# A four-layer graph network: 24 of 100 node units leave the row pass and run inside the first convolution

## What was changed

The row pass now takes node units 0 to 75 and the 25 source units. Node units 76 to 99 run in a new function, first_convolution, one in each turn, between the convolution's own steps. There the convolution keeps its four PSUM banks, and the row units have the other four: one set in place of two. The end rows of the row pass get four buffers in place of two, and the store of a chunk is issued behind the gathers of the next one as before. New semaphores serve both. Parts of the diff that only replace `u % 2` and `1 - b` by the same index modulo `self.sets` are left out, and so are helpers of the new function (loads, gathers, weighting, products, turning, sums) that do what those of `convolution` do.

```diff
 SRC_BUFS = 6
+MAIN_NODES, CONV_NODES = 76, 24
 OUT_BUFS = 3
+ENDS_PER_UNIT, END_BUFS = 2, 4
...
-        convolution(k, "conv1", k.s[2], None, k.d[2], None, "L2_gnn_W1", "b_conv1", k.dh)
+        first_convolution(k, MAIN_NODES, CONV_NODES)
...
-        self.psT = [ctx.enter_context(k.nc.psum_tensor(f"{tag}_psT{b}", [D, CH], F32)) for b in (0, 1)]
-        self.psO = [[ctx.enter_context(k.nc.psum_tensor(f"{tag}_psO{b}{n}", [D, CH], F32)) for n in range(3)] for b in (0, 1)]
+        self.psT = [ctx.enter_context(k.nc.psum_tensor(f"{tag}_psT{b}", [D, CH], F32)) for b in range(sets)]
+        self.psO = [[ctx.enter_context(k.nc.psum_tensor(f"{tag}_psO{b}{n}", [D, CH], F32)) for n in range(3)] for b in range(sets)]
...
-            elif u > 1:
-                pe.wait_ge(s["hT_ready"], 2 * (u - 1))
-                pe.wait_ge(s["mixT_kept"], u - 2) if u > 2 else None
+            elif u >= self.sets:
+                pe.wait_ge(s["hT_ready"], 2 * (u - self.sets + 1))
+                if u > self.sets:
+                    pe.wait_ge(s["mixT_kept"], u - self.sets)
             for t in range(UT // 2):
-                last = pe.transpose(self.psT[b][:, t * P:(t + 1) * P], self.x1[0:P, b, h * (UT // 2) + t], self.k.c["identity"][0:P, 0:P])
+                last = pe.transpose(self.psT[u % self.sets][:, t * P:(t + 1) * P], self.x1[0:P, b, h * (UT // 2) + t], self.k.c["identity"][0:P, 0:P])
...
-            if u > 1:
-                pe.wait_ge(s["out_ready"], 3 * (u - 2) + n + 1)
+            if u >= self.sets:
+                pe.wait_ge(s["out_ready"], 3 * (u - self.sets) + n + 1)
...
-        rows = RowPass(k, s, ctx, "rows")
-        ends = ctx.enter_context(nc.sbuf_tensor("rows_ends", [D, 2, T, D], F32))
+    with stage(nc, "rows", ["index"] + RowPass.SINGLE, RowPass.PAIRED, max(OUT_BUFS, END_BUFS)) as s, ExitStack() as ctx:
+        rows = RowPass(k, s, ctx, "rows", 0, MAIN_NODES, k.slots // (UT * D), 2)
+        ends = ctx.enter_context(nc.sbuf_tensor("rows_ends", [D, END_BUFS, T, D], F32))
...
+        def ends_of(u):
+            at = [min(max(v, 0) * ENDS_PER_UNIT // 2, 2 * per_end) for v in (u, u + 1)]
+            return range(*at)
         def gathers_before(g):
-            return 16 * T * (g // 2 + 1)
+            return 16 * T * (g // END_BUFS + 1)
...
-                    pool.wait_ge(s["gathered"][g % 2], gathers_before(g))
-                    to, done = (k.s[0], s["stored_s0"]) if g < per_end else (k.d[0], s["stored_d0"])
-                    pool.dma_start(chunk(to, g % per_end), ends[:, g % 2]).then_inc(done[g % 2], 16)
-            def gather(g):
-                if not 0 <= g < 2 * per_end:
-                    return
-                ix = k.src_ix if g < per_end else k.dst_ix
-                b, n = g % 2, g % per_end
-                if g == 0:
-                    pool.wait_ge(s["index"], 32)
-                elif g > 1:
-                    done = s["stored_s0"] if g - 2 < per_end else s["stored_d0"]
-                    pool.wait_ge(done[b], 16 * ((g - 2) % per_end // 2 + 1))
-                for t in range(T):
-                    pool.indirect_dma_start(out=ends[:, b, t], out_offset=None, in_=k.args["x"],
-                                            in_offset=bass.IndirectOffsetOnAxis(ap=ix[:, n * T + t:n * T + t + 1], axis=0),
-                                            bounds_check=k.n_nodes - 1, oob_is_err=False).then_inc(s["gathered"][b], 16)
+                    pool.wait_ge(s["gathered"][g % END_BUFS], gathers_before(g))
+                    to = k.s[0] if g < per_end else k.d[0]
+                    pool.dma_start(chunk(to, g % per_end), ends[:, g % END_BUFS]).then_inc(s["stored_ends"][g % END_BUFS], 16)
+            def gather(u):
+                for g in ends_of(u):
+                    ix = k.src_ix if g < per_end else k.dst_ix
+                    b, n = g % END_BUFS, g % per_end
+                    if g == 0:
+                        pool.wait_ge(s["index"], 32)
+                    elif g >= END_BUFS:
+                        pool.wait_ge(s["stored_ends"][b], 16 * (g // END_BUFS))
+                    for t in range(T):
+                        pool.indirect_dma_start(out=ends[:, b, t], out_offset=None, in_=k.args["x"],
+                                                in_offset=bass.IndirectOffsetOnAxis(ap=ix[:, n * T + t:n * T + t + 1], axis=0),
+                                                bounds_check=k.n_nodes - 1, oob_is_err=False).then_inc(s["gathered"][b], 16)
+                    store_ends(g - 1)
+                    if g == 2 * per_end - 1:
+                        store_ends(g)
...
+def first_convolution(k, first_unit, units):
+    nc, c = k.nc, k.c
+    pairs = k.pairs
+    tag, own, table, weight, bias, out = "conv1", k.s[2], k.d[2], "L2_gnn_W1", "b_conv1", k.dh
+    single = ["start", "weighted_ready", "rowsT_ready", "sum_ready", "product_ready", "h_ready"]
+    with stage(nc, tag, single, ["loaded_s", "loaded_d", "gathered", "stored"], SRC_BUFS) as s, \
+            stage(nc, tag + "_rows", RowPass.SINGLE, RowPass.PAIRED, OUT_BUFS) as rs, ExitStack() as ctx:
+        rows = RowPass(k, rs, ctx, tag + "_rows", first_unit, units, 0, 1)
...
+        def all_turns(turn):
+            def pair(t):
+                return Pair(t // 2, t % 2) if 0 <= t < pairs else None
+            for t in range(-4, max(pairs + 1, units + 1)):
+                turn(t, *(pair(t + ahead) for ahead in (3, 1, 0, -1)))
...
+        @block.sync
+        def _(sp):
...
+            def turn(u, early, gathering, front, back):
+                load_src(early, front, 0)
+                store(back, 0)
+                rows.load(sp, u + 4)
+                load_dst(gathering, 0)
+                rows.store(sp, u - 1)
+                store(back, 1)
+                load_dst(gathering, 1)
+                load_src(early, front, 1)
+            all_turns(turn)
...
+        @block.scalar
+        def _(act):
...
+            def turn(u, early, gathering, front, back):
+                rows.act_keep_turned(act, u, 0)
+                weigh(front, 0)
+                rows.act_root2(act, u - 1)
+                rows.act_relu(act, u, 0)
+                weigh(front, 1)
+                rows.act_keep_turned(act, u, 1)
+                rows.act_root3(act, u - 1)
+                rows.act_scale(act, u + 1, 0)
+                rows.act_relu(act, u, 1)
+                rows.act_scale(act, u + 1, 1)
+                rows.act_root1(act, u + 2)
+                rows.act_square(act, u, 0)
+                rows.act_square(act, u, 1)
+                rows.act_square(act, u, 2)
+                rows.act_dots(act, u)
+                rows.act_rootz(act, u)
+            all_turns(turn)
+        @block.tensor
+        def _(pe):
...
+            def turn(u, early, gathering, front, back):
+                rows.pe_out(pe, u - 1, 2)
+                rows.pe_turn_rows(pe, u, 0)
+                product(back, 0)
+                rows.pe_hidden(pe, u, 0)
+                turn_weighted(front, 0)
+                rows.pe_turn_rows(pe, u, 1)
+                product(back, 1)
+                rows.pe_hidden(pe, u, 1)
+                turn_weighted(front, 1)
+                rows.pe_turn_mix(pe, u - 1)
+                rows.pe_mix(pe, u - 1, 0)
+                rows.pe_mix(pe, u - 1, 1)
+                rows.pe_mix(pe, u - 1, 2)
+                rows.pe_out(pe, u, 0)
+                rows.pe_out(pe, u, 1)
+            all_turns(turn)
+        @block.vector
+        def _(dve):
...
+            def turn(u, early, gathering, front, back):
+                rows.dve_inverse1(dve, u + 1)
+                scan(front, 0)
+                added(back, 0)
+                rows.dve_stats(dve, u + 2)
+                rows.dve_keep_mix(dve, u - 1)
+                rows.dve_gain(dve, u - 1)
+                rows.dve_out(dve, u - 1, 0)
+                rows.dve_variance(dve, u + 2)
+                rows.dve_out(dve, u - 1, 1)
+                rows.dve_out(dve, u - 1, 2)
+                added(back, 1)
+                rows.dve_bias(dve, u + 3)
+                rows.dve_rows(dve, u + 3)
+                scan(front, 1)
+                rows.dve_second(dve, u)
+                rows.dve_third(dve, u)
+            all_turns(turn)
```

More of the change, by code:

```diff
@@ L668, with __init__ @@
               "shift_ready", "x2_ready"]
[L669 to L675, removed]
+    PAIRED = ["loaded", "stored_out", "stored_x1", "gathered", "stored_ends", "stored_x2"]
+    def __init__(self, k, s, ctx, tag, first, nodes, sources, sets):
+        self.k, self.s, self.sets = k, s, sets
+        self.first, self.nodes, self.sources = first, nodes, sources
+        self.units = nodes + sources
         P = D
@@ L679, in sb @@
             return ctx.enter_context(k.nc.sbuf_tensor(f"{tag}_{name}", shape, F32))
-        self.x2 = sb("x2", [D, 2, UT, D])
+        self.x2 = sb("x2", [D, 2, UT, D]) if sources else None
```

(143 more changed lines are left out.)

## The program it belongs to

```python
def reference(x, src, dst, edge_weight, ...):
    x = _layernorm(x + L0(x, edge_index, ...))   # relu(attention sum @ Wp.T + bp + h)
    x = _layernorm(x + L1(x, edge_index, ...))   # relu((h + neigh) @ W1 + b1) @ W2 + b2
    x = _layernorm(x + L2(x, edge_weight, ...))  # two graph convolutions, below
    x = _layernorm(x + L3(x, edge_index_t, ...)) # elu(attention sum + bias)
    return x

def _graph_conv(h, e_weight, src, dst, W, b, out_norm, in_norm):
    feat_src = h * out_norm[:, None]
    msg = feat_src[src] * e_weight[:, None]
    agg = jax.ops.segment_sum(msg, dst, num_segments=h.shape[0])
    agg = agg * in_norm[:, None]
    return jax.nn.relu(agg @ W + b)
```

## The kernel as it stood

| stretch of the trace | what runs | PE busy | DVE | ACT | POOL | clock | DMA share |
|---|---|---|---|---|---|---|---|
| 500 to 1000 us | row pass, 8.9 us a node unit | 486.29 us | 413.05 | 427.77 | 214.74 | 0.97 | 0.48 |
| 1180 to 1200 us | row pass, last source units | 19.23 us | 8.89 | 13.54 | 11.01 | 1.00 | 0.71 |
| 1220 to 1240 us | row pass, last end rows alone | 1.89 us | 2.29 | 0.00 | 6.60 | 0.50 | 0.41 |
| 1260 to 1280 us | graph and scores | 17.30 us | 19.56 | 1.79 | 0.00 | 1.00 | 0.47 |
| 1900 to 2000 us | edge MLP | 84.32 us | 64.92 | 46.52 | 78.36 | 0.95 | 0.43 |
| 2180 to 2200 us | first convolution begins | 2.63 us | 2.37 | 2.55 | 11.05 | 0.50 | 0.46 |
| 2300 to 2400 us | first convolution | 85.14 us | 37.83 | 24.27 | 76.70 | 0.57 | 0.56 |
| 2440 to 2460 us | first convolution ends | 18.57 us | 6.85 | 2.56 | 5.48 | 0.50 | 0.28 |

### Profiler output for the unedited kernel

One profiled execution on the slowest core, in us unless ns is written; L12 is line 12 of the kernel. 1 busy time (PEld: TensorE's weight loads), 2 busy tenths in 40 slices (PEclk: granted clock), 3 DMA queues, 4 the chain that ended last, 5 costly groups with the idle time before them and its releaser, 6 DMA issues. The chain is left out here.

```text
span 3461.3 us, 51940 instructions
## 1 busy us (share of the span) xinstructions
PE 2832.7 (82%) x13893; PEld 1981.6 (57%) x13893; DVE 2321.0 (67%) x6671; ACT 1826.6 (53%) x6260; POOL 1773.5 (51%) x1708
## 2 busy tenths in 40 slices
PE   4999999999999958884976889689788779934983
PEld 3777777776767635552544556355455569933552
DVE  5888888888888669996974667333477700067883
ACT  4888888888888600002863445222254523312874
POOL 3444444444444510005767776577577567711776
PEclk9999999999999979996988999655555566755555
DMA  3444444444488744433863443455467555502541
GB/s 101 156 153 156 155 156 156 157 155 156 169 250 263 226 113 129 127 115 93 226 186 108 120 122 108 133 158 167 135 193 201 151 147 161 163 26 78 154 148 55
DMA packets 730158, 512.91 MB, mean 148 GB/s; under 512 B 53272, under 2 KB 681473, under 8 KB 729796
## 3 DMA queue, kind: packets, MB, share of 16 engines
q1 hardware_dynamic: 663494, 420.96, 39.3%
q0 software_dynamic: 59200, 75.80, 8.1%
q10 hardware_dynamic: 7200, 13.14, 1.2%
HBM read 355.40 MB, written 196.98 MB: 160 GB/s over the span
## 5 line engine op out<-in xcount | busy, mean ns | idle before, releaser
L1043 POOL DMA_INDIRECT rows_ends<-in_x,src_ix x200 | 238.9, 1194 | 387.0 <-DMA s<-rows_ends 307.7
L1385 POOL DMA_INDIRECT found<-node_table,src_ix x200 | 202.3, 1011 | 408.2 <-SPq L1109 338.4
L864 PE MATMUL rows_psO<-row_out,rows_x1T 128*125 128x130 f32 (+1 forms) x2000 | 405.6, 286 | 2.1 <-DVE rows_out L989 1.4
L865 PE MATMUL rows_psO<-hidden_out,rows_hT 128*125 128x130 f32 (+1 forms) x2000 | 401.5, 284 | 0.0
L1043 POOL DMA_INDIRECT rows_ends<-in_x,dst_ix x200 | 215.0, 1075 | 306.9 <-DMA d<-rows_ends 241.8
L864 PEld LDWEIGHTS rows_psO<-row_out,rows_x1T 128*125 128x125 f32 (+1 forms) x2000 | 327.3, 199 | 62.5 <-issue 61.1
L865 PEld LDWEIGHTS rows_psO<-hidden_out,rows_hT 128*125 128x125 f32 (+1 forms) x2000 | 317.2, 199 | 0.0
L1738 ACT ACTIVATE conv_weighted<-conv_src,edge_scale 128x128 f32<-128x128 f32 x400 | 127.6, 389 | 352.1 <-DMA conv_src<-d,found 207.1
L2240 POOL DMA_INDIRECT out<-b_out,out_ix x200 | 200.6, 1003 | 185.6 <-ACT b_out L2229 125.9
L847 PE MATMUL rows_psT<-rows_x1T,hidden_in 128*128 128x500 f32 (+1 forms) x500 | 268.2, 618 | 31.7 <-ACT rows_x1T L841 31.6
L1761 PEld LDWEIGHTS conv_psA<-c_L_gnn_W,conv_agg 128*128 128x128 f32 x800 | 170.5, 315 | 182.9 <-DVE conv_agg L1826 108.3
(11 more groups left out here) (354 smaller groups left out, 7147.6 us busy)
## 6 DMA issues: line engine op xcount, KB each, us to landing
rows_x<-in_x SPq DMA_DIRECT2D x100, 500.0 KB
out<-rows_out SPq DMA_DIRECT2D x100, 500.0 KB
s<-rows_x SPq DMA_DIRECT2D x50, 512.0 KB, 4.9
b_x<-d SPq DMA_DIRECT2D x100, 256.0 KB, 2.9
conv_src<-s SPq DMA_DIRECT2D x100, 256.0 KB, 3.0
h_dst<-in_dst_ext ACTq DMA_DIRECT2D x50, 256.5 KB
s<-rows_ends POOLq DMA_DIRECT2D x50, 256.0 KB, 6.6
d<-rows_ends POOLq DMA_DIRECT2D x50, 256.0 KB, 5.5
```

Source lines behind the costliest of these rows:

```text
L864: pe.matmul(self.tile(u, t), self.x1T[:, b, h, at:at + P], self.k.row_out[:], start=(t == lo), stop=False, skip_group_check=True)
L865: last = pe.matmul(self.tile(u, t), self.hT[:, b, h, at:at + P], self.k.hidden_out[:], start=False, stop=(t == hi - 1), skip_group_check=True)
L1043: pool.indirect_dma_start(out=ends[:, b, t], out_offset=None, in_=k.args["x"], in_offset=bass.IndirectOffsetOnAxis(ap=ix[:, n * T + t:n * ...
L1385: return pool.indirect_dma_start(out=k.found[:, n], out_offset=None, in_=k.table, in_offset=bass.IndirectOffsetOnAxis(ap=k.src_ix[:, n:n + ...
```

## Expected

TensorE was taken to bound the row pass, and GpSimd the first convolution before the change. Saving 250 us and paying 178 us gave -72 us: 3395 us forecast, range 3345 to 3455 us.

## Timing with the edit

Run time stayed within half a per cent, down by 0.42%.

The changed kernel takes 3452.02 us, the median of 11 runs (3445.78 to 3462.80); the kernel before takes 3467.18 us in 11 runs (3457.90 to 3475.11). The ratio is 0.9958, with a 95% interval of 0.9944 to 0.9973: 15 us faster, where 72 us were forecast.

The account below looks back on a forecast made before the run.

Parts of the forecast that it names:

- The row pass: Row pass: moving 24 node units out at 8.9 us each saves 214 us, 250 us with the end-row saving.
- The end rows: End of the row pass: four buffers finish end rows long before the source units, adding about 35 us of saving.
- The first convolution: First convolution: a turn grows from 10.4 to an estimated 17 us, costing 178 us with filling and draining.
- filling and draining: First convolution: filling and draining the unit's pipeline adds some 20 us to the 158 us of longer turns.
- The clock in the convolution: First convolution: dense turns were expected to raise TensorE's low clock, as the edge MLP, 84% busy, held 0.95.
- the strongest way to a slower kernel: First convolution: gaps keep 1.2 GHz, turns take 27 us, kernel about 3620 us; slower by over 0.2% had chance 0.13.
- The sum: Whole kernel: -250 us in the row pass and +178 us in the first convolution give -72 us.

## Looking back

### Why the prediction was wrong

**The row pass: the step that failed.** The prediction held that node units keep their 8.9 us because TensorE is busy 98% of the stretch, and that four buffers let GpSimd gather end rows twice as fast at no price to the units; with the wait at the end gone it counted 250 us saved. Measured: 155.1 us. That is the main cause of the small gain: the faster gathers took time of DMA engines that the units' loads and stores needed. While the gathers run a node unit takes 10.44 us, with VectorE waiting 74.5 us of 500 us for loads of rows. From 100 to 700 us 57.3 units (613, 218 and 86 matmuls, over 16) took 600 us; at 8.91 us they would have taken 511 us. That is 89 of the 95 us that are missing. Shown by isolation: with only the four end buffers put into the kernel before, it took 3515.51 us, 1.0146 times the kernel before's time. With the changed kernel's loads and stores issued as 112 and 13 partitions in place of 125, and every gather kept, the unit took 8.96 us, the row pass saved 246.3 us (1237.65 - 991.34), and the kernel took 3376.40 us. A transfer of 125 partitions runs on 5 of the 16 DMA engines; it ends with 5 completion packets, and behind the gathers its queue keeps 5.0 engines busy. The row pass before stood against two limits at once: TensorE at 98%, and those five engines, whose queue kept 28.5% x 16 = 4.56 of them busy beside the gathers' packets. The mean DMA share of 0.43 hid the second. After the change the gathers' queue was busy for 28.2% of 16 engines in place of 14.0%, and the units' for 24.9% in place of 28.5%.

**Why not another cause.** Too few buffers for a long load: a third buffer of loaded rows left the kernel at 3448.26 us and moved VectorE's wait to the stores (64.9 us). Two transfers in place of one: a split of 115 and 10 partitions, which leaves the 115 on five engines, took 3433.02 us against 3376.40 us with 112 and 13. It saved 24 us of the row pass all the same, of which the record explains only a part. GpSimd's work or the clock by itself: the clock fell from 0.97 to 0.90 with the waits and was back at 0.98 once the transfers were spread, with GpSimd busy for 329.75 us of 400 us against 323.50 us: it followed and did not lead.

**The end rows.** The step said that with four buffers they would be done long before the source units, which was right: the store of the last chunk is issued at 696.60 us, and the stage ends at 1082.58 us. That this adds 35 us was right in kind: with the transfers spread, 246 of the forecast 250 us appear, in a profiled execution that was the fastest of four. The 13 us a chunk, 6.5 us of them a wait for a store, that this step started from was a property of the shared engines too: with the changed kernel's end buffers set back to two, chunks took 8.5 us once the units were through, and that kernel took 3532.91 us.

**The first convolution: right, the size near.** The step said that TensorE's own work of 6.4 us a turn, a unit's 8.7 us and the waits of a single set of PSUM banks make a turn of 17 us instead of GpSimd's 10.4 us, and with filling and draining 178 us more. Measured: 96 matmuls, or 6 units, in each 100 us from 2100 us on, 16.67 us a turn, and 155.8 us more in all. TensorE was busy 92.71 us of 100 us there, 15.5 us a turn. The estimate of 20 us for filling and draining was too high; 24 x (16.67 - 10.4) is 150.5 us already, and 5 us are left.

**The clock in the convolution: right.** It was expected to rise with dense turns and reads 0.91 where it was 0.50 to 0.57. What was named as the strongest way to a slower kernel, turns of 27 us at a clock of 1.2 GHz, didn't occur.

**The sum.** -155.1 + 155.8 leaves nothing at the end of the first convolution. The 3452.02 us lie inside the forecast range of 3345 to 3455 us, but by luck, near its slow end: the forecast of 3395 us stood on a saving that is not there without the spread transfers, and the convolution's overestimate of 22 us made up for part of the miss.

### What to carry to other kernels

Count the engines that a transfer can use before reading the mean DMA share: here a share that sat flat at 5/16 was five full engines, and not a DMA two thirds idle. Where an engine next to the critical path gets faster, look at what it shares with the path; here one more pair of buffers doubled the pace of the gathers and made the bound loads late. A change that moves work between stages should be read stage by stage: 155 us won and 156 us paid look like "nothing happened" in the total. One small edit, 112 + 13 partitions in place of 125, then made it 3376.40 us against 3467.18 us (85 us by the runs beside it).

### What the runs showed of the hardware

- A load or store of 125 partitions from SyncE's queue ran on 5 DMA engines (5.0 completions a transfer, 5.0 engines busy); as 112 + 13 partitions it ended with 29.0 completions, 16 + 13 (the changed kernel: 3452.02 to 3376.40 us). The Trainium skill, page DMA: Bandwidth & Descriptors, section Rules for kernel authors, says of two transfers to disjoint halves of the partitions not to bother, as both halves run on all 16 engines. A transfer of 125 partitions ran on 5 here, and there the split gained 76 us.
- Queues slow each other on shared engines: in the kernel before, the store of an end chunk landed in 6.6 us (median) beside the transfers of 125 partitions and in 2.8 us beside those of 112 + 13.
- Five full engines moved 119 to 120 GB/s of loads and stores of 4096-byte packets (700 to 780 us), 24 GB/s each.
